# Local attention in a macaron block: ScalarE takes three of the four evictions of the turned softmax, and the banks of the keys and the reciprocals change places

## The chip, the cores and the metric

The kernel runs on one core of one Trainium2 chip. The metric is the device time of one execution in microseconds. Three executions of the kernel before gave 4295.27, 4302.03 and 4309.16 us; the median is 4302.03 us.

## The reference

The input is two sequences of 2048 tokens, 256 wide. A half-weighted two-layer network runs over them, then causal attention with 16 heads, then the half-weighted network again. Each of its two layers is local attention followed by a gated MLP. So the local attention is run four times (two networks of two layers). In the reference it reads, cut to what matters:

```python
qkv = h @ wqkv                       # h: x with half its channels moved by one token
q = l2norm(q) * qs;  k = l2norm(k) * ksc
q, k = rotary_xpos(q, k)
# 8 heads of 64; windows of 128 tokens, each sees itself and the window before it
sim = einsum('bhwid,bhwjd->bhwij', 8.0 * bq, look_around(bk))
attn = softmax(where(mask, -max, sim))
out = einsum('bhwij,bhwjd->bhwid', attn, look_around(bv))
x = x + out @ wo
```

## The kernel before

The program is one launch with all engines written out by hand, and semaphores between them; the order of work on each engine is the order of the code. The local attention is `local(p)`, once for each engine, for p = 0 to 3. It goes over NT = 32 windows of 128 tokens in a software pipeline: `step(s, ...)` does stage a (project the rows of window s to queries, keys and values, rotate and norm them), stage bc (turn queries and keys of window s-1, scores, mask, row maximum, exp) and stage de (turn the softmax of window s-2, multiply with the values, normalise, project out). Steps 0 to 3 and 32, 33 are written out on all engines; the ones between run in a loop over four steps, r = 0 to 3.

On TensorE one step is, in order: `project` (L801), `turn_p` (L814: the softmax of eight heads is transposed in four groups g of four 128x128 tiles, group g into PSUM bank `P_BANK[g]`, that is 3, 4, 5, 6), `turn_qk` (L823: the queries into `Q_BANK`, the keys into `K_BANK`), `turn_r` (L831: the reciprocals of the softmax sums, spread over 64 columns a head, into `R_BANK`), `values` (L844, into bank 7), `scores` (L860: the first half into banks 3 and 4, the second into 5 and 6) and `project_out` (L867). So banks 3 to 6 are used up to three times in a step, and each use waits for the copy that empties the one before.

These copies are PSUM to SBUF, 128x512 fp32. ScalarE empties groups 0 and 2 (L1219, semaphore `pt_act`), then the queries (L1222, `q_saved`), then the reciprocals (L1227, `r_kept`). VectorE empties groups 1 and 3 (L1488, semaphore `pt_dve`) and then the keys (L1491, `k_saved`); ahead of its two softmax copies stand the reciprocal of the sums (L1477), its spreading (L1482, `r_wide`) and the two multiplications that rotate the queries (L1467 and L1468, in `rotate(s, r, 0, ...)`). Ahead of ScalarE's copies stand the eight exps of the step before (L1241) and the two raw copies of the projection (L1215). After the maxima and the row of exps, GpSimd adds the rotated halves (L1764), makes the low part of the next projection's rows (L1757, `h_staged`) and scales the keys (L1774, `k_scaled`).

The keys' bank before is 4, which is also the bank of group 1, emptied by the first of VectorE's two softmax copies. In one step of four (r = 1) VectorE also copies a mask (L1502) between stage de and the maxima.

Of the kernel before, what the change touches and what calls it, by code (L numbers as in the profile page):

```python
# [95 lines left out]
def macaron(nc, x, W_dq, W_uq, W_dkv, W_uk, W_uv, W_o, wqkv, q_scale, k_scale, wo, ln_g, ln_b, w1, b1, w2, b2,  # L96
            tables, constants, out, resid, stages=None):
    ds = bass.ds
    with ExitStack() as ctx:
# [15 lines left out]
        banks = ctx.enter_context(nc.psum_tensor("banks", [P, 8, 512], F32))  # L115
# [54 lines left out]
        PT = cut.take(LH * 2 * P).rearrange("p (g n) -> p g n", g=LH // 2)  # L170
# [132 lines left out]
        p_turned = sem("p_turned")  # L303
        pt_act = sem("pt_act")
# [296 lines left out]


        P_BANK = (3, 4, 5, 6)
        Q_BANK, K_BANK, R_BANK = 3, 4, 5

        def score_bank(hd):

# [127 lines left out]
        def _(pe):  # L735
# [48 lines left out]
            def local(p):  # L784
                def W(k, t, i):
                    return (p * NT + t) * k + i
# [30 lines left out]
                def turn_qk(t, r, others):  # L817
                    pe.wait_ge(k_scaled, W(1, t, 1))
                    for s in range(2):
                        if others:  # L820
                            pe.wait_ge(pt_dve if s else pt_act, W(2, t - 1, 1))
                        for g in range(4):
                            last = nc.tensor.transpose(banks[:, (Q_BANK, K_BANK)[s], g * P:(g + 1) * P],  # L823
                                                       QK[:, s * INNER + g * P:s * INNER + (g + 1) * P], ident)
                        last.then_inc(qk_turned, 1)

                def turn_r(t):
                    pe.wait_ge(r_wide, W(1, t, 1))
                    pe.wait_ge(pt_act, W(2, t, 2))
                    for g in range(4):  # L830
                        last = nc.tensor.transpose(banks[:, R_BANK, g * P:(g + 1) * P], RX[:, g * P:(g + 1) * P], ident)  # L831
                    last.then_inc(r_ready, 1)

                def values(t, r, first):
                    if not first:
                        pe.wait_ge(x_added, W(1, t - 1, 1))
                    pe.wait_ge(v_saved, W(1, t, 1))
                    for g in range(4):
                        pe.wait_ge(pt_dve if g % 2 else pt_act, W(2, t, g // 2 + 1))
                        for s in (0, 1):  # L840
                            slot = r if s == r % 2 else (r + 3) % 4
                            for h in (0, 1):
                                hd = 2 * g + h
                                last = mm(banks[64 * h:64 * h + 64, 7, g * P:(g + 1) * P], V[:, slot, hd * LD:(hd + 1) * LD],  # L844
                                          PT[:, g, (2 * h + s) * P:(2 * h + s + 1) * P], start=(s == 0), stop=(s == 1))
                    last.then_inc(o_ready, 1)

                def scores(t, others):
                    pe.wait_ge(q_saved, W(1, t, 1))
                    pe.wait_ge(k_saved, W(1, t, 1))  # L850
                    for q in range(2):
                        if others and q:
                            pe.wait_ge(r_kept, W(1, t - 1, 1))
                            pe.wait_ge(pt_dve, W(2, t - 1, 2))
                        for gg in range(2):
                            for h in range(2):
                                g = 2 * q + gg
                                at, c = score_bank(2 * g + h)
                                rows = slice(64 * h, 64 * h + 64)
                                last = mm(banks[:, at, c:c + 2 * P], QT2[rows, g, :], KT[rows, :, g, :], start=True, stop=True)  # L860
                        last.then_inc(s_ready, 1)
# [303 lines left out]
        def _(act):  # L1165
# [29 lines left out]
            def local(p):  # L1195
# [13 lines left out]
                def step(s, r, a, bc, de, t0=None):  # L1209
# [4 lines left out]
                                act.wait_ge(rot_done, W(4, s - 1, 2 * c + 2))  # L1214
                            nc.scalar.activation(QR[:, c * INNER:(c + 1) * INNER], banks[:, c, :], ACT.Copy).then_inc(qk_raw, 1)  # L1215
                    if de:
                        for i, g in enumerate((0, 2)):
                            act.wait_ge(p_turned, W(4, s - 2, g + 1))
                            nc.scalar.activation(PT[:, g, :], banks[:, P_BANK[g], :], ACT.Copy).then_inc(pt_act, 1)  # L1219
                    if bc:  # L1220
# [184 lines left out]
        def _(dve):  # L1405
# [46 lines left out]
            def local(p):  # L1452
                def W(k, t, i):
                    return (p * NT + t) * k + i
# [18 lines left out]
                def step(s, r, a, bc, de, t0=None):  # L1473
                    t2, t1 = s - 2, s - 1
                    if de:
                        dve.wait_ge(p_done, W(8, t2, 8))
                        nc.vector.reciprocal(RS, SUM).then_inc(recip, 1)  # L1477
                        dve.wait_ge(recip, W(1, t2, 1))
                        if t0 != 2:
                            dve.wait_ge(r_ready, W(1, t2 - 1, 1))  # L1480

                        cp(RX.rearrange("p (h n) -> p h n", h=LH), RS.unsqueeze(2).to_broadcast([P, LH, LD])).then_inc(r_wide, 1)  # L1482
                    if a:
                        rotate(s, r, 0, t0 == 0)
                    if de:
                        for g in (1, 3):
                            dve.wait_ge(p_turned, W(4, t2, g + 1))
                            cp(PT[:, g, :], banks[:, P_BANK[g], :]).then_inc(pt_dve, 1)  # L1488
                    if bc:
                        dve.wait_ge(qk_turned, W(2, t1, 2))  # L1490
                        cp(KT[:, (r + 3) % 2, :, :], banks[:, K_BANK, :].rearrange("p (g n) -> p g n", g=4)).then_inc(k_saved, 1)  # L1491
# [434 lines left out]
```

## Time and profile before

| | before |
|---|---|
| median of three executions | 4302.03 us |
| profiled execution: device time | 4300.96 us |
| profiled execution: span, first to last instruction | 4299.2 us |
| lowest and highest | 4295.27, 4309.16 us |
| TensorE busy, share of the span | 90% |
| VectorE, ScalarE, GpSimd busy | 67%, 56%, 31% |
| granted TensorE clock, mean over the span | 0.963 |

The four local attentions lie, by the first and last matmuls of L823, between 110 and 540 us for the first and end at 4010 us for the last. Within one, TensorE's order repeats every four steps.

### The profile page before, as it was taken

The page shows a single profiled execution, that of the slowest core. Times are in us where ns is not written, and L with a number is a line of the kernel's source. Part 1 is how long each engine was busy: PE and PEld are TensorE (multiplying, and loading weights), DVE is VectorE, ACT ScalarE, POOL GpSimd, SP SyncE. Part 2 cuts the span into 40 slices and gives each one's busy share as a digit, 9 for nine tenths or more (in the row PEclk, how much of TensorE's full clock was granted, in tenths as well). Part 3 has the DMA queues.
Part 4 walks back from the last instruction along what each step waited for, and adds up shares of the span by engine and source line. Part 5 has one row for each costly group of instructions (what it writes and reads, how often), then busy time and mean ns, then how long its engine had stood idle before and what let it go on. Part 6 is the DMA issues. An engine that isn't in the chain of part 4 may idle for free. (4 is left out here: it accounts for less than half of the span.)

```text
span 4299.2 us, 81805 instructions
## 1 busy us (share of the span) xinstructions
PE 3874.0 (90%) x26448; PEld 2734.0 (64%) x26448; DVE 2879.9 (67%) x6488; ACT 2425.1 (56%) x4797; POOL 1348.8 (31%) x1202
## 2 busy tenths in 40 slices
PE   5999989899979958999999999979998998999797
PEld 4788867688867633444444444358887776888675
DVE  3888845688865537777777777258887457888554
ACT  2667644466654312666666666736676445766542
POOL 1555511255531122111111111035554104555211
PEclk8999989999989986999999999989999999999998
DMA  4000010000000000000000000020000100000002
GB/s 138 1 0 0 0 48 0 15 1 0 0 7 0 19 23 3 4 3 3 3 3 3 4 3 3 1 93 1 0 0 7 41 0 15 0 0 0 8 0 78
DMA packets 43296, 56.99 MB, mean 13 GB/s; under 512 B 19824, under 2 KB 35008, under 8 KB 42304
## 3 DMA queue, kind: packets, MB, share of 16 engines
q1 hardware_dynamic: 43072, 54.16, 3.8%
q8 instruction: 121, 1.98, 0.2%
q14 instruction: 103, 0.84, 0.1%
HBM read 39.98 MB, written 12.59 MB: 12 GB/s over the span
## 5 line engine op out<-in xcount | busy, mean ns | idle before, releaser
L1674 DVE TENSOR_REDUCE arena<-banks 128x1 f32<-128x512 f32 (+3 forms) x1280 | 718.8, 606 | 308.4 <-PE banks L1056 156.6
L1241 ACT ACTIVATE local_space<-local_space 128x256 f32<-128x256 f32 x1024 | 601.3, 589 | 362.5 <-DVE local_space L1522 362.5
L1368 ACT ACTIVATE arena<-banks 128x1024 f32<-128x1024 f32 (+3 forms) x640 | 553.8, 894 | 279.7 <-PE banks L1104 146.0
L1056 PE MATMUL banks<-arena 96*128 96x512 bf16 (+3 forms) x1280 | 426.2, 368 | 38.3 <-ACT arena L1354 18.9
L1764 POOL TENSOR_TENSOR local_space<-local_space 128x1024 f32<-128x1024 f32 x128 | 301.7, 2357 | 436.1 <-DVE local_space L1468 436.1
L801 PE MATMUL banks<-wq_hi,ht_hi 128*128 128x512 f32 x768 | 319.4, 416 | 60.3 <-POOL ht_lo L1757 60.3
L1104 PE MATMUL banks<-arena 108*128 108x512 bf16 (+3 forms) x1280 | 352.2, 349 | 1.8 <-ACT arena L1368 1.2
L1056 PEld LDWEIGHTS banks<-arena 96*128 96x128 bf16 x1280 | 116.6, 98 | 363.5 <-DVE arena L1674 194.4
L1587 DVE SCALAR_TENSOR_TENSOR local_space<-banks,layer_space,local_space 128x512 f32<-128x512 f32 (+1 forms) x192 | 143.9, 750 | 289.9 <-ACT local_space L1289 182.8
L1770 POOL TENSOR_TENSOR local_space<-local_space,half_neg 128x8 f32<-128x8 f32 x128 | 210.9, 1648 | 396.2 <-DVE local_space L1532 396.2
L1517 DVE CUSTOM_DVE_ANT_0 local_space<-banks,const 128x256 f32<-128x256 f32 x800 | 291.6, 421 | 45.5 <-PE banks L860 43.9
L801 PE MATMUL banks<-wq_lo,ht_hi 128*128 128x512 f32 x768 | 307.7, 401 | 0.0
L801 PE MATMUL banks<-wq_hi,ht_lo 128*128 128x512 f32 x768 | 306.5, 399 | 0.0
L1119 PE MATMUL banks<-arena 128*32 128x512 f32 (+3 forms) x2560 | 300.2, 541 | 0.0
L935 PE MATMUL banks<-hn_hi,w_hi 128*128 (+1 forms) x704 | 293.9, 417 | 0.0
L935 PE MATMUL banks<-hn_lo,w_hi 128*128 (+1 forms) x704 | 275.7, 392 | 0.0
L935 PE MATMUL banks<-hn_hi,w_lo 128*128 (+1 forms) x704 | 275.6, 391 | 0.0
L867 PEld LDWEIGHTS banks<-local_space,layer_space 128*128 128x128 f32 x2048 | 238.2, 191 | 45.5 <-issue 41.1
L867 PE MATMUL banks<-local_space,layer_space 128*128 128x128 f32 x2048 | 262.6, 281 | 3.5 <-DVE local_space L1497 3.5
L814 PE MATMUL banks<-const,local_space 128*128 128x128 f32 x2048 | 252.0, 274 | 14.8 <-ACT local_space L1241 14.8
L860 PE MATMUL banks<-local_space 64*128 64x256 f32 x2048 | 255.7, 389 | 3.5 <-DVE local_space L1491 3.5
L814 PEld LDWEIGHTS banks<-const,local_space 128*128 128x128 f32 x2048 | 231.0, 141 | 38.3 <-ACT local_space L1241 10.7
(164 smaller groups left out, 8257.5 us busy)
## 6 DMA issues: line engine op xcount, KB each, us to landing
resid<-XB SPq DMA_DIRECT2D x2, 4098.0 KB, 12.4
layer_space<-in_tables SPq DMA_DIRECT2D x4, 2048.0 KB, 15.6
layer_space<-in_L_ffn_wqkv SPq DMA_DIRECT2D x4, 1536.0 KB, 10.8
XB<-resid SPq DMA_DIRECT2D x12, 512.0 KB, 7.6
layer_space<-in_L_ffn_w SPq DMA_DIRECT2D x8, 640.0 KB
arena<-in_L_attn_x SPq DMA_DIRECT2D x8, 512.0 KB, 5.0
out<-arena SPq DMA_DIRECT2D x8, 512.0 KB, 3.0
XB<-resid SPq DMA_DIRECT2D x4, 513.0 KB, 5.8
```

Source lines behind the costliest of these rows:

```text
L801: last = mm(banks[:, c, :], h[:, r % 2, k, :], w[:, k, c * INNER:(c + 1) * INNER], start=(k == 0 and i == 0), stop=(k == 1 and i == 2))
L814: last = nc.tensor.transpose(banks[:, P_BANK[g], c:c + P], S[:, 2 * g + h, s * P:(s + 1) * P], ident)
L867: last = mm(banks[:, 7, c * P:(c + 1) * P], wo_sb[:, k, c * P:(c + 1) * P], OT[:, k, :], start=(k == 0), stop=(k == 3))
L935: last = mm(banks[:, 2 + 2 * s + c % 2, :], w[:, k, a:a + P], h[:, hk], start=(i == 0), stop=(i == 5))
L1056: last = mm(bank[:, 0:w], QT[own][0:KS, h, (4 * qb + r) * P:(4 * qb + r + 1) * P], KTc[own][0:KS, h, kc * BLK:kc * BLK + w], start=True, s ...
L1104: last = mm(bank[:, 0:w], KTc[par][0:KS + MROWS, hd, kt * P:(kt + 1) * P], QT[par][0:KS + MROWS, hd, qb * BLK + j * P:(qb + 1) * BLK], sta ...
L1119: last = mm(banks[32 * h:32 * h + VW, 6, j * P:BLK], VS[par][:, kt, h, :], PR[:, t % 2, h, 0:w], start=(kt == 0), stop=(kt == 4 * qb + 3))
L1241: nc.scalar.activation(S[:, h, :], S[:, h, :], ACT.Exp, bias=NMX[:, h:h + 1], scale=RN[:, rn, h:h + 1], accum_out=SUM[:, h:h + 1]).then_in ...
L1368: nc.scalar.activation(PR[:, t % 2, 2 * hp:2 * hp + 2, 0:w], banks[:, 2 * hp:2 * hp + 2, 0:w], ACT.Exp, scale=CSCALE).then_inc(e_done, 1)
L1517: nc.vector.tensor_tensor_reduce(out=S[:, hd, :], in0=banks[:, at, c0:c0 + 2 * P], in1=mask, scale=1.0, scalar=-3e38, op0=ALU.add, op1=ALU ...
L1674: nc.vector.reduce_max(MXP[qb % 2][:, r * HG + h, kc:kc + 1], banks[:, bank_of(kind, it), 0:w], AX.X).then_inc(s1_max, 1)
L1764: gt(QK, T1, T2, ALU.add).then_inc(qk_sum, 1)
```

## The change

Three things are changed, all inside `local(p)`.

1. The keys are turned in bank 5 and the reciprocals in bank 4, instead of the other way round.
2. ScalarE empties softmax groups 0, 2 and 3, VectorE group 1 alone.
3. VectorE's one softmax copy stands ahead of the rotation of the queries, not behind it.

The semaphores follow: the keys' turn waits for the second softmax copy of ScalarE, the reciprocals' turn for VectorE's one, and `scores` waits for the reciprocals' copy (`r_kept`) already ahead of its first half, since that writes bank 4.

```diff
-        Q_BANK, K_BANK, R_BANK = 3, 4, 5
+        Q_BANK, K_BANK, R_BANK = 3, 5, 4
...
                 def turn_qk(t, r, others):
...
                     for s in range(2):
                         if others:
-                            pe.wait_ge(pt_dve if s else pt_act, W(2, t - 1, 1))
+                            pe.wait_ge(pt_act, W(3, t - 1, s + 1))
...
                 def turn_r(t):
                     pe.wait_ge(r_wide, W(1, t, 1))
-                    pe.wait_ge(pt_act, W(2, t, 2))
+                    pe.wait_ge(pt_dve, W(1, t, 1))
...
                 def values(t, r, first):
...
-                        pe.wait_ge(pt_dve if g % 2 else pt_act, W(2, t, g // 2 + 1))
+                        if g == 1:
+                            pe.wait_ge(pt_dve, W(1, t, 1))
+                        else:
+                            pe.wait_ge(pt_act, W(3, t, max(g, 1)))
...
                 def scores(t, others):
...
-                        if others and q:
-                            pe.wait_ge(r_kept, W(1, t - 1, 1))
-                            pe.wait_ge(pt_dve, W(2, t - 1, 2))
+                        if others:
+                            pe.wait_ge(pt_act if q else r_kept, W(3, t - 1, 3) if q else W(1, t - 1, 1))
...
                     if de:
-                        for i, g in enumerate((0, 2)):
+                        for g in (0, 2, 3):
                             act.wait_ge(p_turned, W(4, s - 2, g + 1))
...
+                    if de:
+                        dve.wait_ge(p_turned, W(4, t2, 2))
+                        cp(PT[:, 1, :], banks[:, P_BANK[1], :]).then_inc(pt_dve, 1)
                     if a:
                         rotate(s, r, 0, t0 == 0)
-                    if de:
-                        for g in (1, 3):
-                            dve.wait_ge(p_turned, W(4, t2, g + 1))
-                            cp(PT[:, g, :], banks[:, P_BANK[g], :]).then_inc(pt_dve, 1)
```

What this makes of the order on three engines is shown on one of the first steps in which all three stages run. In the names, `local_space` is the local attention's SBUF, `banks` is PSUM; the brackets hold the semaphores that the row waits for. TensorE before, from the queries' turn on:

```order
L823 MATMUL banks<-const,local_space 128x128 [waits pt_act]
L823 MATMUL banks<-const,local_space 128x128 x3
L823 MATMUL banks<-const,local_space 128x128 [waits pt_dve]
L823 MATMUL banks<-const,local_space 128x128 x3
L829 REGISTER_ALU [waits r_wide]
L831 MATMUL banks<-const,local_space 128x128 [waits pt_act]
L831 MATMUL banks<-const,local_space 128x128 x3
L844 MATMUL banks<-local_space 64x128 [waits pt_act,v_saved,x_added]
L844 MATMUL banks<-local_space 64x128 x3
```

And in the changed kernel:

```order
L823 MATMUL banks<-const,local_space 128x128 [waits pt_act]
L823 MATMUL banks<-const,local_space 128x128 x3
L821 REGISTER_ALU
L823 MATMUL banks<-const,local_space 128x128 [waits pt_act]
L823 MATMUL banks<-const,local_space 128x128 x3
L831 MATMUL banks<-const,local_space 128x128 [waits pt_dve,r_wide]
L831 MATMUL banks<-const,local_space 128x128 x3
L847 MATMUL banks<-local_space 64x128 [waits pt_act,v_saved,x_added]
L847 MATMUL banks<-local_space 64x128 x3
```

The keys' turn (the second pair of L823) waits for `pt_act` where it waited for `pt_dve`, and the reciprocals' turn (L831) the other way round. The numbers of later lines grow by 2 or 3.

ScalarE before, from the softmax copies to the squares' wait:

```order
L1218 ISA
L1219 ACTIVATE local_space<-banks 128x512 [waits p_turned]
L1218 REGISTER_ALU
L1219 ACTIVATE local_space<-banks 128x512 [waits p_turned]
L1221 ISA
L1222 ACTIVATE local_space<-banks 128x512 [waits qk_turned]
L1224 REGISTER_ALU
L1226 ISA [waits r_ready]
L1227 ACTIVATE local_space<-banks 128x512 [waits o_normed]
```

And in the changed kernel:

```order
L1220 ISA
L1221 ACTIVATE local_space<-banks 128x512 [waits p_turned]
L1220 REGISTER_ALU
L1221 ACTIVATE local_space<-banks 128x512 [waits p_turned]
L1220 REGISTER_ALU
L1221 ACTIVATE local_space<-banks 128x512 [waits p_turned]
L1223 ISA
L1224 ACTIVATE local_space<-banks 128x512 [waits qk_turned]
L1226 REGISTER_ALU
L1228 ISA [waits r_ready]
L1229 ACTIVATE local_space<-banks 128x512 [waits o_normed]
```

A third softmax copy (now L1221) stands ahead of the queries' copy (now L1224).

VectorE before, from the reciprocal to the keys' copy:

```order
L1477 RECIPROCAL local_space<-local_space 128x8 [waits p_done]
L1482 COPY local_space<-local_space 128x512 [waits r_ready,recip]
L1459 ISA
L1467 TENSOR_TENSOR local_space<-local_space,layer_space 128x512 [waits qk_sum,qk_raw]
L1468 TENSOR_TENSOR local_space<-local_space,layer_space 128x512
L1487 REGISTER_ALU
L1488 COPY local_space<-banks 128x512 [waits p_turned]
L1487 REGISTER_ALU
L1488 COPY local_space<-banks 128x512 [waits p_turned]
L1491 COPY local_space<-banks 128x512 [waits qk_turned]
```

And in the changed kernel:

```order
L1479 RECIPROCAL local_space<-local_space 128x8 [waits p_done]
L1484 COPY local_space<-local_space 128x512 [waits r_ready,recip]
L1486 REGISTER_ALU
L1487 COPY local_space<-banks 128x512 [waits p_turned]
L1461 ISA
L1469 TENSOR_TENSOR local_space<-local_space,layer_space 128x512 [waits qk_sum,qk_raw]
L1470 TENSOR_TENSOR local_space<-local_space,layer_space 128x512
L1492 COPY local_space<-banks 128x512 [waits qk_turned]
```

One softmax copy (now L1487) stands ahead of the queries' rotation, the other is gone, and the keys' copy (now L1492) follows the rotation directly.

## Rows read from the trace of the kernel before

**Rows 1.** The page, part 1: busy time, share, instructions of each engine.

```profile
PE 3874.0 (90%) x26448; PEld 2734.0 (64%) x26448; DVE 2879.9 (67%) x6488; ACT 2425.1 (56%) x4797; POOL 1348.8 (31%) x1202
```

**Rows 2.** Busy time by stretch: stretch, span, PE, PEld, DVE, ACT, POOL, clock, DMA.

```profile
90.00:560.00 470.00, 433.33 (x3522) 368.39 (x3522) 377.88 (x1067) 315.57 (x803) 240.45 (x162) 0.98 0.00 0
```

**Rows 3.** Waits from 120 to 555 us: who waited for whom, total, times, longest.

```profile
ACT local_space L1241 <- DVE local_space L1522: 88.0, 31, 4.2
...
PE banks L823 <- DVE local_space L1488: 14.7, 31, 0.7
...
PE banks L823 <- ACT local_space L1219: 4.9, 7, 0.7
```

**Rows 4.** L823 over the whole span: TensorE idle before it, total, times.

```profile
  DVE local_space L1488: 58.7, 123
  ACT local_space L1219: 19.7, 28
```

**Rows 5.** TensorE in order of time: start, duration, line, and idle before it.

```profile
110.33 1.03 PE L823 MATMUL banks<-const,local_space 128*128 128x128 f32 x8
...
314.95 1.91 PE L814 MATMUL banks<-const,local_space 128*128 128x128 f32 x16
316.69 0.60 PE L823 MATMUL banks<-const,local_space 128*128 128x128 f32 x4
317.70 0.66 PE L823 MATMUL banks<-const,local_space 128*128 128x128 f32 x4 [0.41 <-DVE local_space L1488]
318.19 0.60 PE L831 MATMUL banks<-const,local_space 128*128 128x128 f32 x4
...
320.62 2.00 PE L860 MATMUL banks<-local_space 64*128 64x256 f32 x16
...
324.36 0.48 PE L801 MATMUL banks<-wq_hi,ht_hi 128*128 128x512 f32 x1
...
344.90 0.66 PE L823 MATMUL banks<-const,local_space 128*128 128x128 f32 x4 [0.70 <-ACT local_space L1219]
346.25 0.66 PE L823 MATMUL banks<-const,local_space 128*128 128x128 f32 x4 [0.69 <-DVE local_space L1488]
```

**Rows 6.** TensorE's weight loads for the turns of rows 5.

```profile
316.58 0.47 PEld L823 LDWEIGHTS banks<-const,local_space 128*128 128x128 f32 x4
...
318.09 0.47 PEld L831 LDWEIGHTS banks<-const,local_space 128*128 128x128 f32 x4
```

**Rows 7.** ScalarE beside rows 5.

```profile
315.69 0.58 ACT L1219 ACTIVATE local_space<-banks 128x512 f32<-128x512 f32 x1
316.45 0.60 ACT L1219 ACTIVATE local_space<-banks 128x512 f32<-128x512 f32 x1 [0.18 <-PE banks L814]
317.33 0.60 ACT L1222 ACTIVATE local_space<-banks 128x512 f32<-128x512 f32 x1 [0.28 <-PE banks L823]
318.96 0.60 ACT L1227 ACTIVATE local_space<-banks 128x512 f32<-128x512 f32 x1 [1.04 <-PE banks L831]
...
344.26 1.06 ACT L1219 ACTIVATE local_space<-banks 128x512 f32<-128x512 f32 x2
```

**Rows 8.** VectorE beside rows 5.

```profile
315.26 0.55 DVE L1482 COPY local_space<-local_space 128x512 f32<-128x512 f32 x1 [0.19 <-DVE local_space L1477]
...
316.96 1.28 DVE L1488 COPY local_space<-banks 128x512 f32<-128x512 f32 x2
318.40 0.69 DVE L1491 COPY local_space<-banks 128x512 f32<-128x512 f32 x1 [0.15 <-PE banks L823]
...
320.81 0.69 DVE L1497 TENSOR_TENSOR local_space<-banks,local_space 128x512 f32<-128x512 f32 x1 [0.52 <-PE banks L844]
```

**Rows 9.** GpSimd beside rows 5: the staging that the next projection waits for.

```profile
322.84 0.65 POOL L1757 TENSOR_TENSOR ht_lo<-XA,ht_hi 128x256 fp32r<-128x256 f32 x1
```

**Rows 10.** TensorE in the last step of the first local attention.

```profile
551.05 1.12 PE L831 MATMUL banks<-const,local_space 128*128 128x128 f32 x4
```

**Rows 11.** VectorE in the same step.

```profile
550.65 1.28 DVE L1488 COPY local_space<-banks 128x512 f32<-128x512 f32 x2
```

## What the change will do, predicted

> **What bounds the kernel now.** I read the page first: TensorE is busy 90% of the span, no other engine over 67% [rows 1]. The change touches only the local attention, so I read one of its four runs by itself: in 470 us TensorE is busy 433, VectorE 378, ScalarE 316, at a granted clock of 0.98 [rows 2]. The reader is to see that TensorE is the bound there, with some idle time left. Third, who waits for whom in that stretch: ScalarE's exps wait for VectorE for 88.0 us, 31 times, about 2.8 us each, which is spare time of ScalarE; TensorE has hardly a wait other than at one line, L823, the turn of the queries and keys [rows 3]. Over the whole span TensorE is idle there 58.7 us for VectorE's softmax copy L1488 (123 recorded times, once a step) and 19.7 us for ScalarE's L1219 (28 times, one step in four) [rows 4].
>
> Fourth, one step in order of time [rows 5]. The softmax turns start at 314.95, the queries' turn at 316.69, and the keys' turn not before 317.70: it waits for bank 4, which VectorE empties with the first of two copies begun at 316.96 [rows 8]. That copy is late because the spreading of the reciprocals and two multiplications stand ahead of it. Everything behind on TensorE (reciprocals 318.19, values, scores 320.62, next projection 324.36) follows without another stall. So this bubble is on the path, 31 times in each run.
>
> **What the change does to that bubble.** The keys' turn now waits for ScalarE's second softmax copy.
>
> Size of the bubble. Sixteen transposes take 316.69 - 314.95 = 1.74 us, so four take 0.435 [rows 5]; the eight unstalled ones at 110.33, 1.03 us to the visible end, fit that. Without a wait the reciprocals' turn would start 0.87 after the queries' turn; it starts 318.19 - 316.69 = 1.50 after. The bubble costs 0.63, of which 0.41 shows as idle: a stall costs its idle time plus 0.22 (0.165 in which the end of the last transpose becomes visible, 0.055 for the slower first four behind a stall: 0.49 against 0.435).
>
> New release. ScalarE's second softmax copy starts at 316.45 and ends at 317.05 [rows 7]. VectorE's copy ends some 0.69 after 316.96, at 317.65, and TensorE goes on at 317.70, so a release takes 0.05 to 0.06; the new one comes at 317.11. The keys' turn would be due at 317.125. But its weight load runs 0.11 ahead of its matmul when nothing stalls (316.58 against 316.69) [rows 6], and I take it that this load carries the wait, since in a stall the load comes late too: from release to the reciprocals' turn it is 0.49 now. So the latter starts at 317.60 instead of the ideal 317.56: 0.04 of the bubble stays. Saved in this step: 318.19 - 317.60 = 0.59 = idle 0.41 + 0.18.
>
> The step with the late exps (one in four, behind the mask copy) [rows 5, 7]: ScalarE's two copies start at 344.26 and end at 345.32, release 345.38; the reciprocals' turn comes at 345.87 instead of 346.25 + 0.49 = 346.74, so 0.87 = idle 0.69 + 0.18 again. The queries' turn there still waits its 0.70 for ScalarE's first copy; that term is unchanged, since the first copy keeps its place.
>
> Sum: 58.7 + 123 x 0.18 = 80.8 us [rows 4].
>
> **Is the third copy of ScalarE free?** It takes some 0.51 from start to start (1.06 for two) [rows 7]. Ahead of it nothing moves; behind it the queries' copy starts at about 317.46 instead of 317.33. It is needed by the scores, now at about 320.03 (320.62 less 0.59). The reciprocals' copy starts 0.77 after their turn before (318.96 against 318.19); now at about 318.3, done at 318.9. This matters more than before, as the first half of the scores now writes its bank: margin 1.1 us. Up to the exps ScalarE has the 2.8 us of idle time [rows 3], of which 0.5 goes. If that cover were gone, each 0.1 us would cost 12 us over 124 steps.
>
> **VectorE.** It loses one copy (0.6) and does the other before the rotation. Its spreading ends at 315.81 [rows 8]; group 1 is turned 0.87 after 314.95 and visible 0.19 later (as group 2: 316.26 by the pitch, 316.45 on ScalarE), so the copy runs from 316.01 to 316.7, the two multiplications to about 317.85, and the keys' copy, before 0.70 behind its turn, can start at 317.8: no later than now relative to TensorE. It must be done by 320.03; it is at 318.5. The normalisation (L1497) waits for TensorE for 0.52 before and after. The reciprocals' turn waits for this copy: 316.75 against 317.60, free.
>
> **GpSimd.** The next projection waits for the staging that ends at 323.49; it starts at 324.36 [rows 5, 9], margin 0.87. The staging follows VectorE's second rotation, which moves forward by 0.57 where TensorE moves by 0.59, so the margin stays.
>
> **Other edits.** TensorE has the same instructions; in some steps one register instruction more between the values' groups. Such instructions stand ahead of the turns already and the pitch of 0.435 holds over them, so I cost it at nothing; at 0.1 us each, an upper guess from the pitch of a transpose, it would be 12 us. In the last step of each run the reciprocals' turn waited for ScalarE and starts at 551.05 [rows 10]; now it waits for VectorE's copy, begun at 550.65 [rows 11], +0.69 + 0.05 = 551.39: 0.34 lost, four times, 1.4 us.
>
> **Weighed against the skill.** The price of the moved copy: 0.60 on ScalarE and 0.69 on VectorE for 128x512 fp32 out of PSUM [rows 7, 8]. The Trainium skill, "VectorE: DVE Perf Modes", section on the TRN2 errata, gives cycles that come, as an estimate, to (172 + 512) / 1.2 GHz = 570 ns and (120 + 512) / 0.96 = 658 ns; the trace is 30 ns above both. By its figure the release would come 0.03 us sooner in each step and the sum would be some 4 us larger. Against the change speaks the Trainium skill, "Perfetto Trace Analysis", section "Optimizing Scalar/DVE Operations": that VectorE is the faster one where it has a performance mode, and that work goes to ScalarE when VectorE is saturated. The trace disagrees on the first for this shape (0.69 against 0.60), and VectorE at 378 of 470 us isn't saturated; what counts here is which engine is free at 316.4, not which has less to do.
>
> **Likeliest, 0.78: the bubble goes.** 4300.96 - 80.8 + 1.4 = 4221.6 us for the profiled execution; the median of the runs shown is 1.1 above it, so 4222.6 us. Its own range: 4212 (no remainder of 0.04 in 124 steps, 5 us, and the spread of the runs before, about 7 either way) to 4234 (register instructions cost 0.1).
>
> **Rival 1, 0.10: half of it.** ScalarE's second copy comes later than in the rows, or another link of the same step (keys' copy, reciprocals' copy) has less margin than I read. For: the release comes 0.015 ahead of the due time, so each delay of ScalarE shows at once; the two raw copies and the first softmax copy run back to back up to 316.27. Against: group 2 is waited for, by 0.18, in the ordinary step. A delay of 0.3 us a step is 37 us: about 4260 us.
>
> **Rival 2, 0.05: no change.** The saved time is waited for elsewhere in the same step, at the scores or at the next projection, as the four-step pattern would be set by the loop from scores over maxima and exps to the first softmax copy. For: in one step of four that loop does end last (0.70). Against: the bubble lies in front of the scores, so the loop starts earlier with TensorE; 4302 us. The Trainium skill, "Perfetto Trace Analysis", "Consistent bubbles", would name too few banks as a cause of such a gap; the number of banks stays, so by that rule alone the time would stay too.
>
> **Rival 3, 0.07: slower.** The scores' first half now waits for the reciprocals' copy, the fifth thing in ScalarE's row behind the exps. If it came 1.1 us later than worked out, it would begin to cost; from 1.7 us on it eats the whole gain of 0.6, and at 2.0 us the kernel is 0.3 x 124 = 37 us slower: 4339 us. For: ScalarE executes in order, and everything put on it delays all behind. Against: the extra is 0.5, not 1.7.
>
> **The numbers.** 4222.6 us; faster by over 0.3% (13 us, about what this measurement can tell from no change) 0.88, within 0.3% 0.05, slower 0.07. The range for 8 in 10 takes the likeliest case and part of the first rival: 4208 to 4250 us.
>
> **What would show it.** Right: TensorE's idle time at the keys' turn for VectorE is gone, and at most some hundredths a step for ScalarE stand there; the queries' turn still waits 0.70 for ScalarE in one step of four, 28 times; the period of four steps falls by four times 80.8 / 124, about 2.6 us; ScalarE has 128 softmax copies more, VectorE 128 fewer. Wrong: a wait of L862 (scores) for ScalarE's reciprocals' copy, of the projection for GpSimd's staging, or a keys' turn that waits for ScalarE by more than 0.1 us a step.

## The result, and the profile after

The changed kernel takes 4228.16 us (median of four, 4227.17 to 4229.44) beside 4299.21 us for the kernel before: ratio 0.9831, 95% interval 0.9813 to 0.9849, some 71 us less. On another chip, beside the experiments, it was 4224.75 against 4304.39 us: 0.9819 (0.9806 to 0.9833), some 80 us less. Forecast were 4222.6 us and 79.4 us.

The page of the profile after, part 1 (for [rows 1]), then TensorE's idle time at L823 over the whole span (for [rows 4]):

```profile
PE 3855.5 (91%) x26448; PEld 2741.4 (65%) x26448; DVE 2800.9 (66%) x6360; ACT 2475.8 (59%) x4925; POOL 1349.8 (32%) x1202
```

```profile
its engine sat idle before it (us, times) until:
  ACT local_space L1221: 20.2, 28
```

Of the two releasers in [rows 4] one is gone, VectorE's 58.7 us. The other is what it was, 28 times, 20.2 us against 19.7. VectorE has 128 instructions less, ScalarE 128 more. Now the same stretch in order of time, TensorE first (for [rows 5]; start, duration, line, idle before):

```profile
282.79 1.14 PE L823 MATMUL banks<-const,local_space 128*128 128x128 f32 x8 [0.72 <-ACT local_space L1221]
...
307.14 1.91 PE L814 MATMUL banks<-const,local_space 128*128 128x128 f32 x16
308.89 1.07 PE L823 MATMUL banks<-const,local_space 128*128 128x128 f32 x8
309.80 0.60 PE L831 MATMUL banks<-const,local_space 128*128 128x128 f32 x4
310.33 1.97 PE L847 MATMUL banks<-local_space 128*64 128x128 f32 x32
312.22 2.00 PE L862 MATMUL banks<-local_space 64*128 64x256 f32 x16
...
333.18 1.91 PE L814 MATMUL banks<-const,local_space 128*128 128x128 f32 x16
335.80 1.14 PE L823 MATMUL banks<-const,local_space 128*128 128x128 f32 x8 [0.71 <-ACT local_space L1221]
336.77 0.60 PE L831 MATMUL banks<-const,local_space 128*128 128x128 f32 x4
```

The eight turns of queries and keys are one row now. From the queries' turn to the reciprocals' it is 0.91 us (1.50 before, [rows 5]), against 0.87 for an unbroken run. ScalarE and VectorE beside it (for [rows 7, 8]):

```profile
307.89 0.58 ACT L1221 ACTIVATE local_space<-banks 128x512 f32<-128x512 f32 x1
308.65 1.09 ACT L1221 ACTIVATE local_space<-banks 128x512 f32<-128x512 f32 x2 [0.18 <-PE banks L814]
309.62 0.60 ACT L1224 ACTIVATE local_space<-banks 128x512 f32<-128x512 f32 x1
310.56 0.60 ACT L1229 ACTIVATE local_space<-banks 128x512 f32<-128x512 f32 x1 [0.34 <-PE banks L831]
```

```profile
308.21 0.69 DVE L1487 COPY local_space<-banks 128x512 f32<-128x512 f32 x1 [0.21 <-PE banks L814]
308.82 0.68 DVE L1469 TENSOR_TENSOR local_space<-local_space,layer_space 128x512 f32<-128x512 f32 x1
309.42 0.69 DVE L1470 TENSOR_TENSOR local_space<-local_space,layer_space 128x512 f32<-128x512 f32 x1
310.02 0.68 DVE L1492 COPY local_space<-banks 128x512 f32<-128x512 f32 x1
...
312.41 0.69 DVE L1498 TENSOR_TENSOR local_space<-banks,local_space 128x512 f32<-128x512 f32 x1 [0.50 <-PE banks L847]
```

ScalarE's second copy starts 1.51 us after the first softmax turn (1.50 before, [rows 7]), the reciprocals' copy is done at 311.16, 1.06 us ahead of the scores at 312.22, and VectorE still waits half a microsecond for TensorE ahead of the normalisation. Four steps take 335.80 - 282.79 = 53.01 us, read at the queries' turn of the step with the late exps. Before, it was 344.90 - 289.16 = 55.74, by [rows 5] and this row ahead of them:

```profile
289.16 0.66 PE L823 MATMUL banks<-const,local_space 128*128 128x128 f32 x4 [0.69 <-ACT local_space L1219]
```

That is 2.73 us less, forecast 2.6.

### The profile page after: what moved, and what is told of

Read it like the earlier page. It is cut to its first block and busy times, and to the rows that moved or that the text cites. A ratio compares the mean times of both kernels' runs of the same rounds, so it can differ in the third digit from the quotient of the medians.

```text
span 4226.2 us, 81841 instructions
## 1 busy us (share of the span) xinstructions
PE 3855.5 (91%) x26448; PEld 2741.4 (65%) x26448; DVE 2800.9 (66%) x6360; ACT 2475.8 (59%) x4925; POOL 1349.8 (32%) x1202
## 5 line engine op out<-in xcount | busy, mean ns | idle before, releaser
L847 PE MATMUL banks<-local_space 128*64 128x128 f32 x4096 | 257.5, 280 | 0.0
```

## Experiments

Each was timed beside runs of the kernel before on the same chip. These gave 4304.39 us for the first four experiments, 4303.69 for the next four and 4304.97 for the last two, and differences to the kernel before are against them. The changed kernel itself ran beside the first four only (and for the result); what is said against it further down goes across chips.

**The changed kernel again**, with the three that follow.

> The changed kernel once more, beside the next three on the same chip. Both theories expect what was measured: 0.983 of the kernel before, about 71 us less, and in the profile a time from the third softmax group of the last step to the first matmul of the MLP of 11.3 to 13.7 us in each of the four local attentions, against 9.4 to 10.1 before.

4224.75 us, ratio 0.9819 (0.9806 to 0.9833). But the last steps of this execution were 9.75, 11.93, 9.75 and 11.35 us long, not 11.3 to 13.7 throughout: they differ from one execution to the next (see the section on the prediction).

**The banks alone.**

```diff
-        Q_BANK, K_BANK, R_BANK = 3, 4, 5
+        Q_BANK, K_BANK, R_BANK = 3, 5, 4
...
-                            pe.wait_ge(pt_dve if s else pt_act, W(2, t - 1, 1))
+                            pe.wait_ge(pt_act, W(2, t - 1, s + 1))
...
-                    pe.wait_ge(pt_act, W(2, t, 2))
+                    pe.wait_ge(pt_dve, W(2, t, 1))
...
-                        if others and q:
-                            pe.wait_ge(r_kept, W(1, t - 1, 1))
-                            pe.wait_ge(pt_dve, W(2, t - 1, 2))
+                        if others:
+                            pe.wait_ge(pt_dve if q else r_kept, W(2, t - 1, 2) if q else W(1, t - 1, 1))
```

> Only the two banks change places; ScalarE empties groups 0 and 2, VectorE 1 and 3, behind the queries' rotation, as before. Theory A (what counts is when the copy that frees a bank ends): the keys' turn is free of the wait, but the reciprocals' turn now waits for VectorE's late first copy and starts where the keys' turn started, at 317.70 instead of 318.19 in the step of the prediction: 0.49 us a step saved of the 0.59, 124 x 0.49 = 61 us less the lengthened last steps of 1.2 to 3.6 us each; about 53 us under before (ratio 0.988), and an idle time of about 0.1 us a step in front of the reciprocals' turn. Theory B (what counts is that VectorE has a copy less to do): about no gain, ratio 0.998 to 1.0.

4266.58 us, ratio 0.9914 (0.9901 to 0.9928), 38 us less than before instead of the 53 that theory A gave, and far from theory B. TensorE, and VectorE beside it:

```profile
307.99 1.91 PE L814 MATMUL banks<-const,local_space 128*128 128x128 f32 x16
309.73 1.07 PE L823 MATMUL banks<-const,local_space 128*128 128x128 f32 x8
310.83 0.63 PE L831 MATMUL banks<-const,local_space 128*128 128x128 f32 x4
```

```profile
310.00 1.28 DVE L1487 COPY local_space<-banks 128x512 f32<-128x512 f32 x2
```

The keys' turn is free, and the wait has moved one group on: the reciprocals' turn starts 2.84 us after the first softmax turn, 0.08 behind the release of VectorE's first copy (310.00 + 0.69 + 0.06). So 0.40 us are saved, not 0.49: I had taken the turn to start at the release itself. In one step of four, besides, the queries' turn waits 0.79 instead of 0.70 us: the mask copy ahead of that step's exps takes 1.67 us, 1.53 in the kernel before (for the reason, see the mask copy's experiments). Moving a bank to another releaser pays only as far as the next bank is not freed by the old one.

**The banks, and VectorE's first copy ahead of the rotation**, but VectorE keeps group 3. The edit stands on that of the run before it.

```diff
+                    if de:
+                        dve.wait_ge(p_turned, W(4, t2, 2))
+                        cp(PT[:, 1, :], banks[:, P_BANK[1], :]).then_inc(pt_dve, 1)
                     if a:
                         rotate(s, r, 0, t0 == 0)
                     if de:
-                        for g in (1, 3):
+                        dve.wait_ge(p_turned, W(4, t2, 4))
+                        cp(PT[:, 3, :], banks[:, P_BANK[3], :]).then_inc(pt_dve, 1)
```

> Banks change places and VectorE's copy of group 1 stands ahead of the rotation, but VectorE still does group 3, behind the rotation; ScalarE only 0 and 2. Theory A: as the changed kernel within 4 us (ratio 0.983), since VectorE has 0.5 us of idle time ahead of the normalisation that takes the extra copy; the third copy on ScalarE pays nothing. Theory B: the third copy on ScalarE is needed, VectorE becomes late at the keys' copy or the normalisation by some 0.1 to 0.5 us a step: 12 to 60 us slower than the changed kernel, ratio 0.986 to 0.997.

4256.91 us, ratio 0.9888 (0.9873 to 0.9903), 32 us slower than the changed kernel: theory A fails, the third copy on ScalarE is worth that much. First the step with the late exps: TensorE, then VectorE and GpSimd ahead of those exps:

```profile
339.64 0.66 PE L814 MATMUL banks<-const,local_space 128*128 128x128 f32 x4 [0.35 <-ACT local_space L1240]
341.08 1.14 PE L823 MATMUL banks<-const,local_space 128*128 128x128 f32 x8 [0.78 <-ACT local_space L1218]
```

```profile
330.73 2.14 DVE L1503 COPY local_space<-const 128x256 f32 x1
```

```profile
330.36 2.36 POOL L1765 TENSOR_TENSOR local_space<-local_space 128x1024 f32<-128x1024 f32 x1 [2.86 <-DVE local_space L1467]
```

Then the ordinary steps: TensorE at the turns of one, and VectorE and GpSimd ahead of the exps of another:

```profile
324.63 1.91 PE L814 MATMUL banks<-const,local_space 128*128 128x128 f32 x16
326.47 1.14 PE L823 MATMUL banks<-const,local_space 128*128 128x128 f32 x8
327.45 0.60 PE L831 MATMUL banks<-const,local_space 128*128 128x128 f32 x4
```

```profile
344.08 0.68 DVE L1467 TENSOR_TENSOR local_space<-local_space,layer_space 128x512 f32<-128x512 f32 x1
344.68 0.68 DVE L1498 TENSOR_TENSOR local_space<-banks,local_space 128x512 f32<-128x512 f32 x1
...
347.32 0.57 DVE L1523 SCALAR_TENSOR_TENSOR local_space<-local_space 128x4 f32<-128x4 f32 x1
```

```profile
344.92 2.36 POOL L1765 TENSOR_TENSOR local_space<-local_space 128x1024 f32<-128x1024 f32 x1 [2.86 <-DVE local_space L1467]
347.24 0.63 POOL L1758 TENSOR_TENSOR ht_lo<-XA,ht_hi 128x256 fp32r<-128x256 f32 x1
```

VectorE runs the normalisation without a wait, so the 0.5 us of idle time did take the copy, as theory A had it. But the second rotation ends later against TensorE, and so do GpSimd's addition and staging, and these meet VectorE in two places.

The larger loss is in the step with the late exps. The mask copy (L1503) starts 0.37 us behind GpSimd's addition instead of 0.95, takes 2.14 us instead of 1.55 and ends again 0.15 us behind the addition. The exps come later, and from the first softmax turn to the queries' turn TensorE takes 3.25 us, in the changed kernel 2.62. In two of the other three steps L1523, the 128x4 product that gives ScalarE the exps' bias, takes about 0.6 us instead of 0.16, and in the third 0.49; in the rows above it ends at 347.89, with GpSimd's staging (347.87). There TensorE loses up to 0.17 us a step (1.84 to the queries' turn instead of 1.74 and 0.98 to the reciprocals' instead of 0.91 in the step shown). In all it is 0.97 us per four steps, of it 0.63 by the mask copy. That GpSimd holds L1523 up is read from the ends alone: 88 of these products are long, and they end 0.01 to 0.03 us behind the staging. The two mask experiments below show the mechanism on the mask copy itself.

**No bank swap**, the rest of the change kept.

```diff
-        Q_BANK, K_BANK, R_BANK = 3, 5, 4
+        Q_BANK, K_BANK, R_BANK = 3, 4, 5
...
-                            pe.wait_ge(pt_act, W(3, t - 1, s + 1))
+                            pe.wait_ge(pt_dve if s else pt_act, W(1, t - 1, 1) if s else W(3, t - 1, 1))
...
-                    pe.wait_ge(pt_dve, W(1, t, 1))
+                    pe.wait_ge(pt_act, W(3, t, 2))
...
-                        if others:
-                            pe.wait_ge(pt_act if q else r_kept, W(3, t - 1, 3) if q else W(1, t - 1, 1))
+                        if others and q:
+                            pe.wait_ge(r_kept, W(1, t - 1, 1))
+                            pe.wait_ge(pt_act, W(3, t - 1, 3))
```

> Banks as before (keys 4, reciprocals 5), the rest of the change kept: three copies on ScalarE, VectorE's one copy ahead of the rotation. Theory A: VectorE's copy ends 1.75 us after the start of the softmax turns, before the keys' turn is due (2.065), so no stall is left, also not the 0.04 us a step that ScalarE's release at 2.16 costs in the changed kernel (queries' to reciprocals' turn 0.87 instead of 0.91): 5 us. In the last steps the reciprocals' turn waits for ScalarE's second copy and the spreading, as before, so their 1.4 us come back, and up to 7 us more if the lower clock there came of that wait. About 5 to 12 us faster than the changed kernel, ratio 0.980 to 0.982. Theory B (the bank swap is what removed the wait): the bubble at the keys' turn comes back, ratio near 1.0.

4216.41 us, ratio 0.9796 (0.9782 to 0.9809), 8 us faster than the changed kernel beside it. The two intervals touch, but all five executions (4215.22 to 4219.57 us) lie below all five of the changed kernel (4219.75 to 4231.25). TensorE:

```profile
305.00 1.91 PE L814 MATMUL banks<-const,local_space 128*128 128x128 f32 x16
306.74 1.04 PE L823 MATMUL banks<-const,local_space 128*128 128x128 f32 x8
307.61 0.60 PE L831 MATMUL banks<-const,local_space 128*128 128x128 f32 x4
```

From the queries' to the reciprocals' turn it is 0.87 us, the unbroken run: the 0.04 us that the prediction left standing in each step was real and came of ScalarE's release. So the exchange of banks isn't needed once VectorE's copy stands ahead of the rotation, and costs a little. ScalarE still empties three groups here; the earlier copy with neither the exchange nor the third copy on ScalarE was not run.

**The last step's copy ahead of the reciprocal**, on the changed kernel.

```diff
+                    if de and not bc:
+                        dve.wait_ge(p_turned, W(4, t2, 2))
+                        cp(PT[:, 1, :], banks[:, P_BANK[1], :]).then_inc(pt_dve, 1)
                     if de:
                         dve.wait_ge(p_done, W(8, t2, 8))
...
-                    if de:
+                    if de and bc:
                         dve.wait_ge(p_turned, W(4, t2, 2))
```

> The changed kernel, but in the last step of each local attention VectorE copies group 1 while it waits for the exps, ahead of the reciprocal, so that the reciprocals' turn there waits for the spreading alone. Theory A (the predicted 1.4 us for the last steps were too small since TensorE's longer wait there falls together with its lower clock): the last steps come back to 10.1 us or less each, and the kernel gains 5 to 8 us on the changed one, 0.12 to 0.19%. Theory B (the lower clock comes of something else in the stretch, such as the longer run without a pause before it): only the 0.34 us of the wait come back, 1.4 us in all, and the clock is low for 7 us as in the changed kernel.

4218.75 us, ratio 0.9803 (0.9789 to 0.9816). The median is 6 us below the changed kernel's, but that ran on another chip (0.9819, 0.9806 to 0.9833), and the intervals overlap: unclear. The last steps took 9.92, 10.10, 10.04 and 9.09 us. That is the sign that theory A gave (10.1 us or less each). But three of the four still carry the low clock, for a shorter time, and the changed kernel run again has 9.75 us in two of its four, so this one execution doesn't decide between the theories.

**The kernel before with the longer wait in its last steps.**

```diff
-                def turn_r(t):
+                def turn_r(t, last_step=False):
...
                     pe.wait_ge(pt_act, W(2, t, 2))
+                    if last_step:
+                        pe.wait_ge(pt_dve, W(2, t, 1))
...
-                        turn_r(s - 2)
+                        turn_r(s - 2, not bc)
```

> The kernel before, and in the last step of each local attention alone the reciprocals' turn waits also for VectorE's first softmax copy, which ends 0.34 us after ScalarE's second. Theory A: the last steps grow from 9.4 to 10.1 us to 11.3 or more in most of the four, far more than 0.34, with the granted clock at 0.50 for longer. Theory B: they grow by 0.34 us each.

One execution, 4305.85 us. The last steps: 11.86, 9.69, 11.86, 9.70 us. Two of them are what theory B says, 9.36 + 0.33; the other two carry the low clock. Neither theory holds as put: the wait costs a third of a microsecond, and the lower clock comes or stays away with the same instructions.

**The mask copy moved** behind the keys' copy, where GpSimd is idle (on the changed kernel).

```diff
+                    if bc and r == 1 and t0 is None:
+                        off = C_FIRST - (C_FIRST - C_EVEN) * ((t1 % WPB + WPB - 1) // WPB)
+                        cp(MC, const[:, ds(off, 2 * P)]).then_inc(mask_set, 1)
                     if a:
                         rotate(s, r, 1, t0 == 0)
...
                         if r == 1 and t0 is None:
-
-                            off = C_FIRST - (C_FIRST - C_EVEN) * ((t1 % WPB + WPB - 1) // WPB)
-                            cp(MC, const[:, ds(off, 2 * P)]).then_inc(mask_set, 1)
                             dve.wait_ge(mask_set, p * (NT // 4 - 1) + t1 // 4)
```

> The changed kernel, and the mask copy of one step in four (1.55 us for 128x256, where GpSimd's 2.35 us addition runs beside it) stands behind the keys' copy, where GpSimd is idle. Theory A (the copy is long because it waits for GpSimd's addition to end): it takes 0.4 us or less there, the exps of that step start 1.2 to 1.5 us earlier, the queries' turn loses its wait of 0.72 us in the 28 steps, and the kernel gains 28 x (0.72 + 0.22) = 26 us on the changed one, ratio to before about 0.977. Theory B (the copy is slow by itself, for its register-held address): it takes 1.5 us there too, pushes the second rotation by that, and the kernel is the same or slower by up to 28 x 1 us.

4198.8 us, ratio 0.9753 (0.9739 to 0.9766), 26 to 29 us under the changed kernel, as theory A gave. The mask copy's place in the changed kernel, with GpSimd beside it, and then in this one:

```profile
326.03 1.55 DVE L1503 COPY local_space<-const 128x256 f32 x1
```

```profile
325.08 2.35 POOL L1765 TENSOR_TENSOR local_space<-local_space 128x1024 f32<-128x1024 f32 x1 [2.41 <-DVE local_space L1470]
```

```profile
319.64 0.29 DVE L1495 COPY local_space<-const 128x256 f32 x1
```

```profile
316.84 1.82 POOL L1777 TENSOR_TENSOR local_space<-local_space,half_neg 128x8 f32<-128x8 f32 x1
321.29 2.36 POOL L1765 TENSOR_TENSOR local_space<-local_space 128x1024 f32<-128x1024 f32 x1 [2.62 <-DVE local_space L1470]
```

The same copy takes 0.29 us instead of 1.55, all 28 times. In its old place it ends at 327.58, 0.15 us behind GpSimd's addition (327.43). The same holds over the kernels that differ in how far the addition has come when the copy starts: 0.37 us into it (this is the kernel in which VectorE keeps group 3) the copy takes 2.14 us, at 0.84 (the banks alone) 1.67, at 0.97 (the kernel before) 1.53, at 0.99 (the reciprocals' copy late, below) 1.51, and it ends 0.15 us behind the addition each time. So this wait was in the kernel before too. The 20 us of idle time before the queries' turn are gone.

**The mask as a two-input operation** in its old place (on the changed kernel).

```diff
-                            cp(MC, const[:, ds(off, 2 * P)]).then_inc(mask_set, 1)
+                            tt(MC, const[:, ds(off, 2 * P)], const[:, ds(off, 2 * P)], ALU.max).then_inc(mask_set, 1)
```

> The changed kernel, and the mask copy keeps its place but is done as a maximum of the mask with itself, a two-input operation. Theory A (a one-input fp32 copy inside SBUF is what has to wait for GpSimd; two-input ones such as the rotations ran beside GpSimd at their usual 0.68 us): it takes about 0.42 us, and the gain is the same 26 us less 28 x 0.1. Theory B (any operation of VectorE inside SBUF waits there, as the 128x4 product of the maxima took 0.57 instead of 0.16 us in one of the other kernels): 1.5 us as before, no gain. Theory C (slow by itself for its register-held address): 1.5 us, no gain, and no gain in the run with the earlier copy either.

4228.36 us, ratio 0.9825 (0.9808 to 0.9843), no gain, theory B:

```profile
323.41 1.69 DVE L1503 TENSOR_TENSOR local_space<-const 128x256 f32 x1
```

```profile
322.46 2.35 POOL L1765 TENSOR_TENSOR local_space<-local_space 128x1024 f32<-128x1024 f32 x1 [2.41 <-DVE local_space L1470]
```

It too waits for GpSimd's addition (to 324.81) and ends 0.29 us behind it. The Trainium skill, "SBUF — State Buffer", section "Who interferes with whom", says that a VectorE instruction with two SBUF inputs contends with a GpSimd instruction that reads SBUF, and that a copy in a two-port mode contends with GpSimd too: the one that comes first has the shared pair of ports for its whole length, and the other is blocked. The traces agree, GpSimd's addition being the first each time: 1.55 and 1.69 us beside it, 0.29 without it. VectorE's work with one input in PSUM (L1498, 0.69 us beside the same addition) isn't touched.

**All together**: no bank swap, and the mask copy moved.

> Banks as before, three softmax copies on ScalarE, VectorE's one copy ahead of the rotation, and the mask copy behind the keys' copy. If the two gains are independent (8 us for leaving the banks, 26 us for the mask copy, both against the changed kernel): about 34 us under the changed kernel, ratio to before 0.973 to 0.975, and no idle time of TensorE left at the turns. If the earlier exps of the mask step make another wait show, the ratio stays at 0.975 to 0.978.

4192.34 us, ratio 0.9742 (0.9729 to 0.9755): 33 us under the changed kernel by the ratios, with 34 expected if the two gains add up. It has the lowest median of all, but its interval overlaps that of the mask copy moved alone (0.9739 to 0.9766), so what leaving the banks adds on top is not shown by these times. TensorE at L823 over the whole span:

```profile
its engine sat idle before it (us, times) until:
  DVE local_space L1488: 0.6, 4
```

**The reciprocals' copy late** (on the changed kernel): on ScalarE it stands behind the squares, the values and the staging. The code is moved as a block.

```diff
-                        nc.scalar.activation(RT, banks[:, R_BANK, :], ACT.Copy).then_inc(r_kept, 1)
                     if a:
...
                             stage(s + 1, (r + 1) % 2)
+                        nc.scalar.activation(RT, banks[:, R_BANK, :], ACT.Copy).then_inc(r_kept, 1)
```

> The changed kernel, but ScalarE copies the reciprocals behind the squares, the values and the next rows' staging, that is at 4.85 us after the start of the softmax turns instead of 3.42, ending at 5.45. The scores' first half is due at 5.08 there, its weights at about 4.98. If the margin of 1.1 us of the prediction is right: TensorE is late by 0.4 to 0.5 us in front of the scores, 124 times, 50 to 62 us, 4275 to 4290 us in all. If the margin is larger than read from the rows: no change, about 4228 us; if it is smaller, or VectorE's normalisation (which waits for the same copy) delays the maxima and so the exps further: over 4300 us.

One execution, 4256.8 us, about 30 us over the changed kernel, where 50 to 62 were expected:

```profile
314.50 2.00 PE L862 MATMUL banks<-local_space 64*128 64x256 f32 x16 [0.28 <-ACT local_space L1237]
```

```profile
313.72 0.63 ACT L1237 ACTIVATE local_space<-banks 128x512 f32<-128x512 f32 x1
```

The copy starts 1.22 us later than in the changed kernel (4.64 against 3.42 after the first softmax turn, at 309.08), and the scores start at 5.42 instead of 5.08: 0.34 us late. So the margin was real and near 0.9 to 1.0 us. 124 x 0.34 = 42 us; 28 times the queries' turn waits about 0.3 us less (0.4 instead of 0.7), which gives 8 to 9 back.

## Why the prediction was right, and where it was off

**What bounds the kernel, and the bubble.** Right. TensorE is the bound, and L823's wait for VectorE was worth more than the idle time that the profile shows for it. The rule "a stall costs its idle time plus 0.22 us" held: the queries' to reciprocals' distance fell from 1.50 to 0.91 us, as forecast (317.60 - 316.69), and the remainder of 0.04 us per step disappears in the kernel without the exchange of banks.

**The sum.** 2.73 us per four steps against 2.6 forecast (four times 80.8 / 124). Over the 31 steps from the first to the last softmax turn, the four local attentions together are 79.1 us shorter in the profiled execution of the changed kernel and 80.5 in the second one, forecast 80.8. Both measured medians lie above the forecast, by 5.6 and 2.2 us. One bound of the prediction was added up wrongly: 4222.6 less 5 and 7 is 4210.6, not 4212; the range that it gave in the end was wider and isn't touched.

**The last steps** are the term that was mis-sized: 1.4 us forecast. From the third softmax group to the MLP's first matmul the kernel before has 10.10, 10.09, 10.10 and 9.36 us, the profiled execution of the changed one 11.92, 11.31, 13.65 and 11.28: 8.5 us more in all. Part of it is the wait as forecast: where TensorE keeps its full clock (granted 1.00 in the changed kernel run again), the last step takes 9.75 us against 9.36, so 0.39 and not 0.34. The rest is clock. TensorE's rows in the two executions of the changed kernel:

```profile
532.55 1.09 PE L831 MATMUL banks<-const,local_space 128*128 128x128 f32 x4 [0.28 <-DVE local_space L1487]
533.57 3.68 PE L847 MATMUL banks<-local_space 128*64 128x128 f32 x32
```

```profile
531.58 0.63 PE L831 MATMUL banks<-const,local_space 128*128 128x128 f32 x4 [0.73 <-DVE local_space L1487]
532.13 1.97 PE L847 MATMUL banks<-local_space 128*64 128x128 f32 x32
```

And the stretches of the first of them (span, busy times, then the granted clock, then DMA):

```profile
528.00:530.00 2.00, 1.04 (x8) 0.56 (x6) 0.29 (x1) 2.00 (x9) 0.00 (x0) 1.00 0.00 0
...
534.00:536.00 2.00, 2.00 (x24) 2.00 (x22) 0.00 (x0) 1.56 (x2) 0.00 (x0) 0.50 0.00 0
...
538.00:540.00 2.00, 1.89 (x16) 1.86 (x16) 0.06 (x1) 0.00 (x0) 0.00 (x0) 1.00 0.00 0
```

With 0.50 granted, that is 1.2 GHz, the same 32 matmuls take 3.68 instead of 1.97 us. Ahead of it TensorE had been waiting for one exp after the other. I first took this drop for an effect of the longer wait. The kernel before with that wait put in showed it in two of its four last steps; the changed kernel in all four in one execution and in two of four in the other; the kernel before in three of four, but short. Over the profiled executions of all the kernels here, the four last steps together lose 2.2 to 4.2 us by it without the longer wait (four executions) and 1.1 to 9.2 us with it (eight). So it scatters from execution to execution, and the profiled one had the most. The clock is low for over 6 us in 10 of the 32 last steps with the longer wait and in 1 of the 16 without it; that is too little to say, and whether the wait makes the drop likelier or longer stays open.

For the profiled execution this gives 79.1 - 8.5 = 70.6 us of the 73.0 that it is shorter; the other 2.4 us lie outside these stretches and were not traced to anything.

**ScalarE's third copy** was free as argued, and the reciprocals' copy has the margin that the forecast gave it (1.06 us, forecast 1.1). By the prediction's own row (1.06 us for two, 0.58 for one) the copies follow each other at 0.48 us and not at 0.51; after, it is 0.485. **VectorE's** times came to a few hundredths. The prediction also says that the trace disagrees with VectorE being the faster engine where it has a performance mode. 0.69 us against 0.60 shows ScalarE the faster one for this shape; no row shows VectorE in such a mode there, so this is no test of it.

**GpSimd** was the weak place of the reasoning, though not of the number. I gave the chain from the second rotation to the staging a margin of 0.87 us and saw only the next projection at its end. That margin is still there (the staging ends at 315.10, the projection starts at 315.96). The runs show two other ends. GpSimd's addition and staging lie just ahead of VectorE's small product in front of the exps (the staging ends at 302.00, L1523 starts at 302.04 in the changed kernel), and the margin there is a few hundredths. And in one step of four the addition lies over VectorE's mask copy with no margin at all: each 0.1 us by which it comes later against that copy makes the copy 0.1 us longer. The change kept clear of the first, and left the second as it was (1.53 us before, 1.55 after), because it took a copy off VectorE. Had I been asked for the change without the third ScalarE copy, I would have been 32 us off, as my expectation for that run was.

**The rivals.** Half the gain, no gain and slower did not come. The mechanism of the third (scores waiting for the reciprocals' copy) exists, and sets in about where it was put.

## What to carry to other kernels

When a repeated bubble sits in front of a reused bank, list for each reuse when its release comes and when it is due, the weight load's lead included; the order of the copies can remove the bubble, and then the exchange of banks is not needed (shown here with ScalarE's third copy in place). Don't count a copy as free because its engine has idle time: follow what its delay pushes on the next engines, here GpSimd, to where they meet VectorE again. A VectorE row that is several times as long as the same row elsewhere can be a wait that shows as busy time; look at what GpSimd does beside it.

## What the runs showed of the hardware

- A 128x256 fp32 copy inside SBUF on VectorE: 0.29 us alone, 1.55 us when begun 0.95 us into a 2.35 us addition on GpSimd, 2.14 us when begun 0.37 us into it; it ended 0.15 us behind the addition in every kernel in which it stood beside it. The same with two inputs: 1.69 us, ending 0.29 us behind. The wait stands inside the instruction's own duration, not as idle time.
- A wait in front of a group of four 128x128 fp32 transposes cost 0.22 us beyond the idle time shown, and a release that by the prediction's working came 0.015 us ahead of the group's due time still cost 0.04 us.
- The granted clock in the same last steps of the same kernel was 1.00 in some executions and 0.50 for some microseconds in others; such a step took 9.75 to 13.65 us in the changed kernel.
